# The first batch's attention ahead of the loop: own PSUM banks per step, grouped loads, the gate ga folded in, values' low parts by way of DRAM, the logits in a bank of their own

## The chip, the cores and the metric

One core of a Trainium2 chip runs the whole kernel. Its engines are TensorE (PE in the rows; PEld is its weight load), VectorE (DVE), ScalarE (ACT), GpSimd (POOL) and SyncE (SP, which issues DMAs here). The metric is the device time of one execution in microseconds; shorter is better.

## What is computed

A transformer block over x of 4 batches x 1024 tokens x 128 channels, cut here to its core:

```python
mod = (silu(c) @ wmod).reshape(B, 6, 1, 128)
sa, ca, ga, sb, cb, gb = (mod[:, i] for i in range(6))
ga = (2 * (ga >= 0) - 1) * maximum(abs(ga), 0.25)      # gb likewise
h = layernorm(x) * (1 + ca) + sa
x = x + ga * attn(h)          # linear attention, 16 heads of 8, plus a convolution of 3 taps
h = layernorm(x) * (1 + cb) + sb
x = x + gb * ffn(h)           # 8 heads of 64, 8 experts, causal softmax attention
# attn(h): q, k = elu(h @ W_qk.T + b_qk) + 1, split in two
#   z = 1 / (q . mean(k) + 1e-6) per head;  kv = rope(k).T @ h / n per head
#   rope(q) @ kv * z  +  conv3(h) + lepe_b
# ffn(h): gates = sigmoid(h @ w_gate); one expert of 8 chosen per token and head;
#   values = gate * (h @ value_experts[chosen]); causal softmax attention over them;
#   output_experts[chosen] @ (gate * result), summed over the heads
```

## The kernel before, in words

Every engine has its own instruction stream, written out by hand, and semaphores order them. Tokens lie on 128 partitions in T = 8 tiles, or channels lie on partitions with 1024 tokens along a row. PSUM has 8 banks of 512 columns.

**Ahead of the loop** (the "stretch before the loop") all inputs are loaded over SP's queue, and the attention of batch 0 runs alone; its steps carry the same names on each engine (`x_turned`, `h_turned`, `keys`, `queries`, `keys_values`, `rotated`, `rotated_back`, `attended`, `conv_turned`, `x1_turned`). All those steps on PE share banks 6 and 7, so each waits until the step before has been read out. ScalarE's first operation (L443) waits for ten loads; PE then forms the modulation vector (L888) and ga along rows (L890); DVE clamps gb and ga (L838 to L842), picks batch 0's modulation (`modb`), casts constants to bf16 (L851 to L854) and clears `q_hm` and `k_l1` (L857 to L860). ScalarE writes the modulated h to `hT` (L450), channels on partitions; PE turns it (L900) into `hn`, tokens on partitions. L916 and L919 are the keys' bias and product, L926 the queries, L932 keys times values, L938 and L943 two rotations, L945 the denominators, L953 the attention's product. DVE adds attention and turned convolution (L663), multiplies by ga (L666) and adds x (L669): this is x1. Its variance (L592 to L598), POOL's power -0.5 (`deviation`, L371), DVE's normalisation (L603, eight passes) and ScalarE's scaling (L476) give the second h, in an upper part rounded to the fast matmul type (`h2_hi`) and a rest (`h2_lo`, L681). PE projects queries and keys of two of the four pairs of heads (L972).

**Each batch of the loop** starts with the gate logits (L1063, in bank 2, after a wait for the batch before to leave that bank: `out_ready`), from which DVE works out the chosen experts (L686 to L696). The value products follow, three matmuls each for (token tile, expert) (L1080 to L1082: upper times upper, upper times the values' rest `v_lo`, rest times upper) in banks n % 4; ScalarE copies the first expert's (L522), DVE puts the others in under a mask (L734). Then come 8 heads of scores, exp and values (L999 to L1056). The last part of a batch multiplies the heads' outputs by the chosen output experts: 32 steps n, in each of which DVE forms a masked operand z (L801) and PE multiplies it (L1153, banks 0 and 1). After n = 1, 5, 9, ... PE spreads the next head's expert numbers over the partitions (L1127, `spread_experts`), for which it waits until the four z of that head are made. Four z buffers go round. Between these steps the next batch's attention runs: dictionaries `between` on PE and on DVE say after which n each of its steps comes. `turn_pair` on PE turns the heads' outputs `o_sb` (four times, counted by `oT_ps`, the last after n = 18).

**The values' rest** `v_lo` = v_exp - `v_hi` is kept in `p_rounded`, a buffer that the scores overwrite in every batch. So SP loads v_exp again for each batch (L337, L348, after `att_ps`), and POOL subtracts anew (L377, eight operations; four ahead of and four behind `deviation(1)` at a boundary).

## Time and profile before

| | us |
|---|---|
| median of the runs | 1115.74 |
| lowest and highest of three | 1114.22, 1118.15 |
| the profiled execution | 1106.66 |
| its span, first to last instruction | 1104.9 |
| busy in it: PE, DVE, ACT, POOL | 1035.1, 747.2, 422.9, 183.2 |

All durations and starting times come from the profiled execution; times of rows count from the start of its span. Busy times are sums over the whole span and hide that its stages have different limits: they are read by stretch. A timeline row gives start, duration from the first to the last of its merged instructions, engine, line, operation, tile written and tiles read, count, and in brackets the idle time of the engine ahead of it with what ended it. A matmul in float32 shows as two records, so x16 of L1063 are eight matmuls.

### The profile page before, as it was taken

The page shows a single profiled execution, that of the slowest core. Times are in us where ns is not written, and L with a number is a line of the kernel's source. Part 1 is how long each engine was busy: PE and PEld are TensorE (multiplying, and loading weights), DVE is VectorE, ACT ScalarE, POOL GpSimd, SP SyncE. Part 2 cuts the span into 40 slices and gives each one's busy share as a digit, 9 for nine tenths or more (in the row PEclk, how much of TensorE's full clock was granted, in tenths as well). Part 3 has the DMA queues.
Part 4 walks back from the last instruction along what each step waited for, and adds up shares of the span by engine and source line. Part 5 has one row for each costly group of instructions (what it writes and reads, how often), then busy time and mean ns, then how long its engine had stood idle before and what let it go on. Part 6 is the DMA issues. An engine that isn't in the chain of part 4 may idle for free.

```text
span 1104.9 us, 23070 instructions
## 1 busy us (share of the span) xinstructions
PE 1035.1 (94%) x8548; PEld 724.3 (66%) x8548; DVE 747.2 (68%) x1253; ACT 422.9 (38%) x533; POOL 183.2 (17%) x114
## 2 busy tenths in 40 slices
PE   5659999999999989999999999999999998999997
PEld 3447768884537767877545776888553776887643
DVE  5358956656686885665686896665669698565463
ACT  1333245554215225544413324555411522654420
POOL 0040231100040132100032023110004114110000
PEclk9969999999999999999998999999999999999999
DMA  6020000000200000000020000000010000000000
GB/s 244 17 79 1 2 2 2 3 2 1 77 19 22 1 1 3 2 2 2 1 96 21 1 2 2 2 3 2 1 72 5 20 2 2 2 2 3 1 1 19
DMA packets 11391, 20.44 MB, mean 19 GB/s; under 512 B 1297, under 2 KB 9874, under 8 KB 10514
## 3 DMA queue, kind: packets, MB, share of 16 engines
q1 hardware_dynamic: 11282, 18.93, 4.8%
q8 instruction: 76, 1.25, 0.4%
q14 instruction: 33, 0.27, 0.1%
HBM read 16.70 MB, written 2.10 MB: 17 GB/s over the span
## 4 chain that ended last, share of the span: by engine, by line
PE 82%; issue 9%; DVE 6%; ACT 2%; POOL 1%; DMA 0%; DVEq 0%; ACTq 0%; POOLq 0%
PE PS L1153 17%; PE PS L1033 15%; PE PS L1056 13%; PE PS L999 7%; PE PS L1080 5%; PE PS L1082 5%; PE PS L1081 5%; PE PS L972 4%; PE PS L900 3%; PE PS L1006 1%; PE PS L1127 1%; PE PS L1042 1%; DVE v_sb L734 1%; DVE qk L801 1%; DVE m L702 1%
## 5 line engine op out<-in xcount | busy, mean ns | idle before, releaser
L539 ACT ACTIVATE p_sb<-PS 128x1024 f32<-128x1024 f32 (+7 forms) x256 | 155.2, 648 | 236.4 <-PE PS L1042 235.8
L1153 PE MATMUL PS<-qk,o_w 128*128 128x512 f32 x512 | 236.6, 608 | 0.4 <-DVE o_sb L755 0.4
L702 DVE TENSOR_REDUCE m<-PS 128x1 f32<-128x640 f32 (+7 forms) x256 | 183.7, 749 | 65.8 <-PE PS L1006 65.6
L801 DVE SCALAR_TENSOR_TENSOR qk<-PS,cst,qk 128x1024 f32<-128x1024 f32 x128 | 158.7, 1278 | 54.3 <-PE PS L1127 42.4
L1056 PE MATMUL PS<-v_sb,p_sb 128*64 128x65 f32 x4608 | 166.7, 225 | 0.0
L1153 PEld LDWEIGHTS PS<-qk,o_w 128*128 128x128 f32 x512 | 94.0, 192 | 107.8 <-issue 103.4
L734 DVE COPY_PREDICATED v_sb<-p_sb,PS 128x512 f32<-128x512 uint32 x224 | 153.4, 734 | 14.2 <-PE PS L1082 13.5
L1056 PEld LDWEIGHTS PS<-v_sb,p_sb 128*64 128x64 f32 x4608 | 146.2, 138 | 16.8 <-issue 2.4
L1033 PE MATMUL PS<-q_hl,k_hh 128*128 128x512 f32 (+3 forms) x384 | 126.4, 383 | 9.2 <-DVE v_sb L734 5.6
L389 POOL TENSOR_TENSOR k_l<-qk,k_hh 64x1024 fp32r<-64x1024 f32 x32 | 75.9, 2372 | 233.8 <-PE PS L1042 232.5
L1080 PE MATMUL PS<-v_hi,h_hi 128*128 128x512 f32 x256 | 108.7, 425 | 0.3
L1033 PE MATMUL PS<-q_hm,k_l 128*128 128x512 f32 (+3 forms) x384 | 107.6, 346 | 0.0
L999 PE MATMUL PS<-k_hh,q_hl 128*128 128x512 f32 (+3 forms) x384 | 102.9, 362 | 2.1 <-DVE m L702 2.1
L1082 PE MATMUL PS<-v_hi,p_rounded 128*128 128x512 f32 x256 | 101.9, 398 | 0.0
L1081 PE MATMUL PS<-p_rounded,h_hi 128*128 128x512 f32 x256 | 101.6, 397 | 0.0
L377 POOL TENSOR_TENSOR p_rounded<-p_sb,v_hi 128x512 fp32r<-128x512 f32 x32 | 46.4, 1481 | 205.5 <-DMA p_sb<-v_exp 203.3
L1033 PEld LDWEIGHTS PS<-q_hm,k_l 128*128 128x128 f32 x384 | 72.4, 189 | 11.3
L488 ACT ACTIVATE qk<-PS 64x1024 f32<-64x1024 f32 x32 | 32.6, 1018 | 118.6 <-PE PS L900 118.2
L407 POOL TENSOR_TENSOR v_sb<-v_sb,gate 128x512 f32<-128x512 f32 x32 | 41.1, 1295 | 217.5 <-DVE v_sb L734 217.5
L1033 PEld LDWEIGHTS PS<-q_hl,k_hh 128*128 128x128 f32 x384 | 62.5, 189 | 20.2 <-issue 9.0
L999 PEld LDWEIGHTS PS<-k_hh,q_hl 128*128 128x128 f32 x384 | 64.9, 190 | 13.9 <-DVE m L702 4.0
L507 ACT ACTIVATE qk<-PS 128x1024 f32<-128x1024 f32 x32 | 32.9, 1027 | 89.5 <-PE PS L972 89.5
(149 smaller groups left out, 1123.7 us busy)
## 6 DMA issues: line engine op xcount, KB each, us to landing
p_sb<-v_exp SPq DMA_DIRECT2D x4, 2048.0 KB, 7.8
x_sb<-x SPq DMA_DIRECT2D x4, 512.0 KB, 4.0
qk<-v_exp SPq DMA_DIRECT2D x1, 2048.0 KB, 9.3
o_w<-o_exp SPq DMA_DIRECT2D x1, 2048.0 KB, 13.7
out<-v_sb SPq DMA_DIRECT2D x4, 512.0 KB, 3.0
qk<-consts SPq DMA_DIRECT2D x1, 640.0 KB
q_hm<-mrow SPq DMA_DIRECT2D x32, 4.0 KB
qk<-w_mod SPq DMA_DIRECT2D x1, 384.0 KB
```

Of the source, the lines that this page charges most:

```text
L389: nc.gpsimd.tensor_tensor(k_l1[own(h), h % 2, :], qk[own(h), 1, h // 2, :], k_hh[own(h), h % 3, :].bitcast(f32), ALU.subtract).then_inc(k_ ...
L539: nc.scalar.activation(p_sb[:, h % 2, P_AT[j]:P_AT[j + 1]], src, ACT.Exp, scale=SCALE).then_inc(prob_ready, 1)
L702: v.tensor_reduce(m8[:, h % 2, t:t + 1], max_slot(h, t)[:, 0:128 * (t + 1)], AX.X, ALU.max).then_inc(max_ready, 1)
L734: v.copy_predicated(v_sb[:, t, :, 0:K], pick, tiles(bank(n % 4), K)).then_inc(val_picked, 1)
L801: v.scalar_tensor_tensor(z[:, n % 4, :], bank(4, 2), const("expert_of")[:, c:c + 1], oT[:, h % 4, :], ALU.is_equal, ALU.mult).then_inc(z_r ...
L999: mm(dst[:, at:to], q, k_hh[:, h % 3, at:to], start=True, stop=True)
L1033: mm(dst[:, at - off:to - off], k[:, j * 128:(j + 1) * 128], q[:, at:to], start=start, stop=True, skip_group_check=not start)
L1056: last = mm(dst[q:q + 64], p_sb[:, h % 2, at + q:at + q + 64], v_sb[:, j, h, :], start=j == 0, stop=j == i)
L1080: mm(bank(n % 4), hi, v_hi[:, e, :], start=True, stop=False)
L1081: mm(bank(n % 4), hi, v_lo[:, e, :], start=False, stop=False)
L1082: mm(bank(n % 4), lo, v_hi[:, e, :], start=False, stop=True).then_inc(val_ps, 1)
L1153: last = mm(bank(i), o_w[:, n, :], z[:, n % 4, i * 512:(i + 1) * 512], start=n == 0, stop=n == H * EC - 1)
```

## The change

- **Loads** are counted in groups: c alone, the six small ones that the attention needs, the three projections and value weights, the rest; w_mod is issued from ScalarE's queue.
- **Modulation** comes ahead of the first normalisation on DVE; ga is clamped as part of the vector (both gates at once) and turned into rows by four PE transposes.
- **ga** is folded into the convolution's weights and bias (`lwb_ga`) and into the copy of `kvz`; x1 is then x plus the turned convolution (`residual`), plus the attention (`residual_2`). In the loop's `between` on DVE one step goes, and variance and normalisation come one n earlier.
- **Banks:** ahead of the loop the keys take banks 4 and 5, the turned h and convolution 0 and 1, keys times values 2, the rotations 3 and 2.
- **Clearing** of `q_hm` and `k_l1` goes from DVE to POOL, at its start.
- **v_lo** is worked out once, by POOL ahead of the loop, from the v_exp already loaded; it shares the place of `o_sb`. SP stores it to a DRAM tensor `v_lower` and loads it again for each next batch after the fourth `turn_pair`. POOL's subtractions at the boundaries go. DVE enters the loop only after the store, ScalarE only after POOL's last subtraction.
- **Logits** go to bank 0, the values to banks (n + 1) % 4; the wait for `out_ready` moves behind the logits, to n = 1. Logits and denominators are issued as two matmuls of 64 output rows each.

Its core:

```diff
-DVE_STEPS = 49
+DVE_STEPS = 48
...
-        o_sb = sb("o_sb", [128, T, H, K])
+        o_sb, v_lo = in_one_place("o_sb", [128, T, H, K], f32, "v_lo", [C, E, H * K], f32r)
+        v_lower = nc.dram_tensor("v_lower", [C, E, H * K], f32).ap()
...
+        def value_slot(n):
+            return bank((n + 1) % 4)
...
+            sp.dma_start(cT_sb[:], c_t).then_inc(c_loaded, 16)
             sp.dma_start(x_sb[:], x_v[0, :, :, :]).then_inc(x_loaded, 16)
...
+            for dst, src in ((cst[:], consts[:, 0:kept]), (wqk_sb[:], w_qk_t), (lwb_sb[:, 0:3], lepe_w),
+                             (lwb_sb[:, 3:4], lepe_b), (bq_sb[:], b_q), (bk_sb[:], b_k)):
+                sp.dma_start(dst, src).then_inc(cst_loaded, 16)
+            for dst, src in ((w_once[0], w_q), (w_once[1], w_k), (v_once, v_exp)):
                 sp.dma_start(dst, src).then_inc(proj_loaded, 16)
+            for dst, src in ((cst_once, consts[:, kept:]), (wg_sb[:], w_gate)):
+                sp.dma_start(dst, src).then_inc(once_loaded, 16)
+            sp.dma_start(o_w[:], o_exp).then_inc(o_loaded, 16)
 
             upto = Counts(sp)
-            sp.wait_ge(att_ps, upto(att_ps, 1))
-            sp.dma_start(v_again, v_exp).then_inc(v_loaded_again, 16)
+            sp.wait_ge(v_lo_ready, 16)
+            sp.dma_start(v_lower, v_lo[:].bitcast(f32)).then_inc(v_lo_stored, 16)
+            sp.wait_ge(v_lo_stored, 16)
             sp.wait_ge(x1_ready, upto(x1_ready, 1))
             sp.dma_start(x_sb[:], x_v[1, :, :, :]).then_inc(x_loaded, 16)
...
                 if again:
-                    sp.wait_ge(att_ps, upto(att_ps, 2))
-                    sp.dma_start(v_again, v_exp).then_inc(v_loaded_again, 16)
+                    sp.wait_ge(oT_ps, upto(oT_ps, HP))
+                    sp.dma_start(v_lo[:].bitcast(f32), v_lower).then_inc(v_lo_ready, 16)
...
-                pool.wait_ge(v_loaded_again, upto(v_loaded_again, 16))
                 for e in experts:
-                    nc.gpsimd.tensor_tensor(v_lo[:, e, :], v_again[:, e, :], v_hi[:, e, :].bitcast(f32),
-                                            ALU.subtract).then_inc(v_lo_ready, 1)
+                    nc.gpsimd.tensor_tensor(v_lo[:, e, :], v_once[:, e, :], v_hi[:, e, :].bitcast(f32),
+                                            ALU.subtract).then_inc(v_lo_ready, 16 // E)
...
                     deviation(0)
-                    lower_values(range(E // 2))
                     deviation(1)
-                    lower_values(range(E // 2, E))
...
+            nc.gpsimd.memset(q_hm[:].bitcast(f32), 0.0).then_inc(zeros_ready, 1)
+            nc.gpsimd.memset(k_l1[:].bitcast(f32), 0.0).then_inc(zeros_ready, 1)
+            pool.wait_ge(zeros_ready, 2)
+            for h in range(2):
+                nc.gpsimd.memset(k_l1[other(h).start:other(h).start + 1, h, :].bitcast(f32), 1.0).then_inc(zeros_ready, 1)
+                pool.wait_ge(zeros_ready, 3 + h)
             deviation(0)
             pool.wait_ge(w_hi_ready, 1)
             for i in range(2):
                 nc.gpsimd.tensor_tensor(w_lo[:, i, :], w_once[i], w_hi[:, i, :].bitcast(f32),
                                         ALU.subtract).then_inc(w_lo_ready, 1)
+            pool.wait_ge(v_hi_ready, 1)
+            lower_values(range(E // 2))
+            pool.wait_ge(v_hi_ready, 2)
+            lower_values(range(E // 2, E))
             deviation(1)
-            pool.wait_ge(v_hi_ready, 1)
             pool.wait_ge(xn_ready, upto(xn_ready, 2 * T))
-            lower_values(range(E))
             keep_x1()
...
+            nc.scalar.dma_start(wmod_sb, w_mod).then_inc(wmod_loaded, 16)
+            act.wait_ge(c_loaded, 16)
...
+            def upper_values(experts):
+                nc.scalar.activation(v_hi[:, experts, :], v_once[:, experts, :], ACT.Copy).then_inc(v_hi_ready, 1)
+
             modulated()
-            h_natural()
-            exp_keys()
+            exp_keys(4)
+            h_natural(0)
             exp_queries()
-            act.wait_ge(proj_loaded, 16 * 4)
+            act.wait_ge(proj_loaded, 16 * 3)
             nc.scalar.activation(w_hi[:, 0, :], w_once[0], ACT.Copy)
             nc.scalar.activation(w_hi[:, 1, :], w_once[1], ACT.Copy).then_inc(w_hi_ready, 1)
-            nc.scalar.activation(v_hi[:], v_once, ACT.Copy).then_inc(v_hi_ready, 1)
+            upper_values(slice(0, E // 2))
+            upper_values(slice(E // 2, E))
             modulated_2()
+            act.wait_ge(v_lo_ready, 16)
...
-                dve.sem_inc(mod_picked, 1)
+                v.tensor_scalar(lwb_ga[:], lwb_sb[:], modb[:, MOD_GA:MOD_GA + 1], None, ALU.mult).then_inc(mod_picked, 1)
...
-                v.tensor_copy(kvz[:, 0:C], bank(6)[:, 0:C]).then_inc(rrkv_ready, 1)
+                v.tensor_tensor(kvz[:, 0:C], bank(at)[:, 0:C],
+                                ga_row[:, bass.ds(nb, 1), :].rearrange("p b c -> p (b c)"),
+                                ALU.mult).then_inc(rrkv_ready, 1)
...
-            def residual():
+            def residual(first=6):
+
                 dve.wait_ge(conv_ps, upto(conv_ps, 1))
-                link(v.tensor_tensor(att[:], att[:], tiles(bank(6, 2)), ALU.add))
-
-            def residual_2(nb):
-                link(v.tensor_tensor(att[:], att[:], ga_row[:, bass.ds(nb, 1), :].broadcast_to([128, T, C]), ALU.mult))
-
-            def residual_3():
-                v.tensor_tensor(x1_next[:], att[:], x_sb[:], ALU.add).then_inc(x1_ready, 1)
+                link(v.tensor_tensor(x1_next[:], x_sb[:], tiles(bank(first, 2)), ALU.add))
+
+            def residual_2():
+                dve.wait_ge(att_ready, upto(att_ready, 1))
+                v.tensor_tensor(x1_next[:], x1_next[:], att[:], ALU.add).then_inc(x1_ready, 1)
...
-                           17: [rotated_back], 19: [attended], 21: [residual], 22: [lambda: residual_2(b + 1)],
-                           23: [residual_3], 25: [residual_stats], 27: [second_norm]}
+                           17: [lambda: rotated_back(b + 1)], 19: [attended], 21: [residual], 22: [residual_2],
+                           24: [residual_stats], 26: [second_norm]}
...
+            h_edges()
             dve.wait_ge(silu_exp_ready, 1)
             link(v.tensor_scalar(sig_sb[:], sig_sb[:], 1.0, None, ALU.add))
             link(v.reciprocal(sig_sb[:], sig_sb[:]))
             v.tensor_tensor(silu_sb[:], sig_sb[:], cT_sb[:], ALU.mult).then_inc(silu_ready, 1)
-            first_norm_2()
-
...
+            dve.wait_ge(x_loaded, upto(x_loaded, 16))
+            variances(x_sb)
+            dve.wait_ge(cst_loaded, 16 * 6)
+            v.tensor_scalar(bq1_sb[:], bq_sb[:], 1.0, None, ALU.add)
+            v.tensor_scalar(bqm_sb[:], bq_sb[:], -1.0, None, ALU.mult)
             dve.wait_ge(mod_ps_ready, 1)
             link(v.tensor_copy(mod_sb[:].rearrange("p m b -> p (m b)"), bank(2)[:, 0:6 * B]))
             for m in (MOD_CA, MOD_CB):
                 link(v.tensor_scalar(mod_sb[:, m, :], mod_sb[:, m, :], 1.0, None, ALU.add))
-            clamp(mod_sb[:, MOD_GB, :], sign_sb[:, 0:B])
+            gates = mod_sb[:, MOD_GA:MOD_GB + 1:MOD_GB - MOD_GA, :]
+            link(v.tensor_scalar(sign_sb, gates, 0.0, 2.0, ALU.is_ge, ALU.mult))
+            link(v.tensor_scalar(sign_sb, sign_sb, -1.0, None, ALU.add))
+            link(v.tensor_tensor(gates, gates, sign_sb, ALU.mult))
+            link(v.tensor_scalar(gates, gates, 0.25, None, ALU.max))
+            link(v.tensor_tensor(gates, gates, sign_sb, ALU.mult))
+            dve.sem_inc(mod_ready, 1)
             link(v.tensor_copy(modb[:], mod_sb[:, :, 0]))
-            dve.sem_inc(mod_picked, 1)
+            v.tensor_scalar(lwb_ga[:], lwb_sb[:], modb[:, MOD_GA:MOD_GA + 1], None, ALU.mult).then_inc(mod_picked, 1)
+            first_norm_2()
+            convolved()
+            keys(4)
+            dve.wait_ge(ga_ps, 1)
+            link(v.tensor_copy(ga_row[:].rearrange("p b c -> p (b c)"), bank(3)))
+            residual(0)
+            queries()
+            dve.wait_ge(once_loaded, 16 * 2)
+            keys_values(2)
             v.tensor_copy(ident_b[:], ident)
+            rotated(3)
             v.tensor_copy(causal_b[:], const("causal"))
+            rotated_back(0, 2)
             v.tensor_copy(causal_tb[:], const("causal_t"))
             v.tensor_copy(row_of_b[:], const("row_of", H))
...
             attended()
-            residual()
-            residual_2(0)
-            residual_3()
+            residual_2()
             residual_stats()
             second_norm()
             lower_h2()
+            dve.wait_ge(zeros_ready, 4)
+            dve.wait_ge(v_lo_stored, 16)
...
-                pe.wait_ge(k_ready, upto(k_ready, 1))
+            def queries(first_batch=False):
+                if not first_batch:
+                    pe.wait_ge(k_ready, upto(k_ready, 1))
                 for i in range(2):
...
                 for t in range(T):
-                    last = mm(bank(7)[:, t * LH:(t + 1) * LH], qT[:, t * 128:(t + 1) * 128], kvz[:, C:C + LH],
-                              start=True, stop=True)
+                    for q in range(0, 128, 64):
+                        last = mm(bank(at + 1)[q:q + 64, t * LH:(t + 1) * LH], qT[:, t * 128 + q:t * 128 + q + 64],
+                                  kvz[:, C:C + LH], start=True, stop=True)
...
-                pe.wait_ge(out_ready, upto(out_ready, 0))
                 for t in range(T):
-                    last = mm(bank(2)[:, t * H * E:(t + 1) * H * E], h2T[:, t * 128:(t + 1) * 128], wg_sb[:],
-                              start=True, stop=True)
+                    for q in range(0, 128, 64):
+                        last = mm(bank(0)[q:q + 64, t * H * E:(t + 1) * H * E], h2T[:, t * 128 + q:t * 128 + q + 64],
+                                  wg_sb[:], start=True, stop=True)
                 last.then_inc(logit_ps, 1)
                 for n, (t, e) in enumerate(VALUE_ORDER):
-                    if n == 2:
+                    if n == 1:
+                        pe.wait_ge(out_ready, upto(out_ready, 0))
+                    if n == 3:
                         pe.wait_ge(top_ready, upto(top_ready, 1))
                     if n >= 4:
                         t4, e4 = VALUE_ORDER[n - 4]
...
                             pe.wait_ge(val_picked, upto(val_picked, PICKS[n - 3]))
                         else:
                             pe.wait_ge(val_first, upto(val_first, t4 + 1))
-                    if t == 0:
-                        pe.wait_ge(v_lo_ready, upto(v_lo_ready, e + 1))
-                        if e == 0:
-                            pe.wait_ge(h2_lo_ready, upto(h2_lo_ready, 1))
+                    if n == 0:
+                        pe.wait_ge(v_lo_ready, upto(v_lo_ready, 16))
+                        pe.wait_ge(h2_lo_ready, upto(h2_lo_ready, 1))
                     hi, lo = (part[:, t * 128:(t + 1) * 128] for part in (h2_hi, h2_lo))
-                    mm(bank(n % 4), hi, v_hi[:, e, :], start=True, stop=False)
-                    mm(bank(n % 4), hi, v_lo[:, e, :], start=False, stop=False)
-                    mm(bank(n % 4), lo, v_hi[:, e, :], start=False, stop=True).then_inc(val_ps, 1)
+                    mm(value_slot(n), hi, v_hi[:, e, :], start=True, stop=False)
+                    mm(value_slot(n), hi, v_lo[:, e, :], start=False, stop=False)
+                    mm(value_slot(n), lo, v_hi[:, e, :], start=False, stop=True).then_inc(val_ps, 1)
...
-            for step in (x_turned, h_turned, keys, queries, keys_values, rotated, rotated_back, attended, conv_turned,
-                         x1_turned):
-                step()
+            pe.wait_ge(silu_ready, 1)
+            pe.wait_ge(wmod_loaded, 16)
+            for m in range(6):
+                last = mm(bank(2)[:, m * B:(m + 1) * B], wmod_view(m), silu_sb[:], start=True, stop=True)
+            last.then_inc(mod_ps_ready, 1)
+            pe.wait_ge(cst_loaded, 16 * 6)
+            x_turned()
+            for i in range(2):
+                key_bias(i, 4)
+            pe.wait_ge(mod_ready, 1)
+            for i in range(B):
+                last = nc.tensor.transpose(bank(3)[:, i * C:(i + 1) * C],
+                                           mod_sb[:, MOD_GA, i:i + 1].broadcast_to([C, 128]), ident)
+            last.then_inc(ga_ps, 1)
+            pe.wait_ge(hT_ready, upto(hT_ready, 1))
+            for n in range(T):
+                last = key_tile(n, 4)
+            last.then_inc(k_ps, 1)
+            h_turned(0)
+            queries(first_batch=True)
+            conv_turned(0)
+            keys_values(2)
+            rotated(3)
+            rotated_back(2)
+            attended()
+            x1_turned()
             pe.wait_ge(w_lo_ready, 2)
+            pe.wait_ge(o_loaded, 16)
```

## Rows read from the trace of the kernel before

**Rows 1.** Stages: window, us; busy PE, PEld, DVE, ACT, POOL; granted clock, DMA, GB/s.
```profile
20.00:40.00 20.00, 12.71 (x28) 6.17 (x27) 9.20 (x13) 5.85 (x8) 0.00 (x0) 1.00 0.00 2
```

**Rows 2.** Timeline of PE before the loop: start, us, operation, [idle before].
```profile
10.80 2.72 PE L888 MATMUL PS<-silu_sb,qk 128*128 128x4 f32 x12 [10.80 <-DVE silu_sb L833]
...
18.88 1.97 PE L900 MATMUL PS<-cst,hT 128*128 128x128 f32 x8 [1.74 <-ACT hT L450]
21.96 2.07 PE L916 MATMUL PS<-bk_sb,ones_sb 1*128 1x512 f32 x2 [1.11 <-ACT v_sb L459]
23.96 2.08 PE L919 MATMUL PS<-wqk_sb,hT 128*128 128x128 f32 x8
...
33.50 3.78 PE L926 MATMUL PS<-hT,wqk_sb 128*128 128x512 f32 x4 [3.46 <-DVE p_sb L624]
40.90 3.81 PE L932 MATMUL PS<-v_sb,p_sb 128*128 128x129 f32 x16 [3.61 <-DVE p_sb L628]
...
49.07 3.50 PE L953 MATMUL PS<-kvz,p_sb 128*128 128x128 f32 x16 [0.82 <-DVE den L644]
...
75.59 2.13 PE L1063 MATMUL PS<-wg_sb,p_sb 128*128 128x64 f32 x16
```

**Rows 3.** The page, DMA issues: tensor, queue, count, size, us to landing.
```profile
x_sb<-x SPq DMA_DIRECT2D x4, 512.0 KB, 4.0
...
out<-v_sb SPq DMA_DIRECT2D x4, 512.0 KB, 3.0
```

**Rows 4.** Timeline of ACT before the loop.
```profile
9.93 0.20 ACT L443 ACTIVATE sig_sb<-cT_sb 128x4 f32<-128x4 f32 x1 [7.91 <-DMA wg_sb<-w_gate]
17.62 1.21 ACT L450 ACTIVATE hT<-PS,modb 128x1024 f32<-128x1024 f32 x1 [7.49 <-DVEq L850]
```

**Rows 5.** Timeline of PE at the first batch boundary.
```profile
267.67 1.99 PE L926 MATMUL PS<-hT,wqk_sb 128*128 128x512 f32 x4
...
287.79 1.86 PE L945 MATMUL PS<-kvz,p_sb 128*128 128x16 f32 x16
...
308.15 0.60 PE L1127 MATMUL PS<-selT_all,row_of_b 8*128 8x512 bf16 x2 [0.41 <-DVE qk L801]
...
317.53 0.60 PE L1127 MATMUL PS<-selT_all,row_of_b 8*128 8x512 bf16 x2 [1.71 <-DVE qk L801]
318.06 3.47 PE L1153 MATMUL PS<-qk,o_w 128*128 128x512 f32 x4
...
337.51 2.44 PE L1063 MATMUL PS<-wg_sb,p_sb 128*128 128x64 f32 x16 [1.97 <-issue]
```

**Rows 6.** Timeline of DVE before the loop.
```profile
15.47 0.18 DVE L845 COPY mod_sb<-PS 128x24 f32<-128x24 f32 x1 [2.65 <-PE PS L890]
...
57.59 1.23 DVE L669 TENSOR_TENSOR p_sb<-p_sb,x_sb 128x1024 f32<-128x1024 f32 x1
...
63.25 2.14 DVE L603 TENSOR_SCALAR p_sb<-p_sb,mv,rstd 128x128 f32<-128x128 f32 x8 [1.75 <-POOL rstd L371]
```

**Rows 7.** Timeline of POOL before the loop and at the first boundary.
```profile
40.64 2.50 POOL L427 TENSOR_TENSOR w_lo<-qk,w_hi 128x512 fp32r<-128x512 f32 x2 [31.45 <-ACT w_hi L566]
...
65.47 10.85 POOL L377 TENSOR_TENSOR p_rounded<-p_sb,v_hi 128x512 fp32r<-128x512 f32 x8 [2.25 <-DVE p_sb L603]
76.27 1.03 POOL L395 COPY x_sb<-p_sb 128x1024 f32<-128x1024 f32 x1
...
304.34 6.92 POOL L377 TENSOR_TENSOR p_rounded<-p_sb,v_hi 128x512 fp32r<-128x512 f32 x4 [67.62 <-DMA p_sb<-v_exp]
```

**Rows 8.** Timeline of DVE at the first batch boundary.
```profile
308.01 2.12 DVE L669 TENSOR_TENSOR p_sb<-p_sb,x_sb 128x1024 f32<-128x1024 f32 x1
...
317.39 5.39 DVE L603 TENSOR_SCALAR p_sb<-p_sb,mv,rstd 128x128 f32<-128x128 f32 x8
```

**Rows 9.** The page, costliest groups: count, busy us, mean ns, idle before.
```profile
L801 DVE SCALAR_TENSOR_TENSOR qk<-PS,cst,qk 128x1024 f32<-128x1024 f32 x128 | 158.7, 1278 | 54.3 <-PE PS L1127 42.4
L1056 PE MATMUL PS<-v_sb,p_sb 128*64 128x65 f32 x4608 | 166.7, 225 | 0.0
```

145 lines of the change are left out of this document (61 added, 84 removed).

## The prediction

> **What bounds the kernel now.** I read the table of stages first, then each engine's timeline where the change works. In the four batches TensorE (PE) is busy nearly all of the time, but from 20 to 40 us only 12.71 of 20 us [rows 1]. That lies in the stretch before the batch loop, where the first batch's attention runs alone: the loop's first logits matmul starts at 75.59 [rows 2], and everything behind it is the four batches. The change rewrites this stretch, so its price is read from the waits there. x takes 4.0 us to land [rows 3], yet ScalarE's first operation waits until 9.93 for the last of ten loads, and the modulated h is begun only at 17.62, after a wait of 7.49 [rows 4], because the modulation vector is worked out behind those loads. VectorE (DVE) then clears buffers ahead of the keys, and each step of the attention waits for the one before it to free banks 6 and 7. PE also runs slowly: the queries' product takes 3.78 us here [rows 2] and 1.99 in the loop [rows 5]. That is the ratio of 1.2 to 2.4 GHz, although the granted clock reads 1.00 for this early part [rows 1]; I let the matmul times decide.
>
> **The stretch before the loop, step by step.**
> Modulation: w_mod comes over ScalarE's queue now, and c first over SP's. With x's 4.0 us to land [rows 3] and an issue at about 2 us (an estimate), w_mod is there at 6; the bounds are 4.0 and the ten loads' 9.93. Six matmuls, 2.72 [rows 2], give 8.8. DVE's short operations up to h took 2.15, from 15.47 [rows 6] to 17.62 [rows 4]; one more at 0.2 gives 11.1. The variance of x and POOL's power for it run beside. Normalising takes 2.14 [rows 6] and now stands behind the modulation on DVE; the last transpose follows by 0.25 (1.97 for eight [rows 2]). h begins at 13.6 and not at 17.62.
> Keys: behind the transposes PE does two bias matmuls (2.07 each), four transposes for ga (1.0) and the key tiles (2 x 2.08) [rows 2]: 13.5 + 4.1 + 1.0 + 4.2 = 22.8. The bias hides the wait for h. The matmuls of ga and ten small operations on its row leave; DVE's clearing goes to POOL.
> Then no PE step waits for a bank: transposes of h (1.97), queries (3.78), transposes of conv (1.97) and keys times values (3.81) [rows 2] go back to back. That is 11.5 at the low clock and about half at the high one. PE has no break there, so I take 8.5: queries end at 27.1, keys times values at 31.3.
> Rotations and denominators: from the end of keys times values (40.90 + 3.81) to the start of attended (49.07) lay 4.4 us [rows 2], in which DVE also did both convolution operations. These come earlier now, and casts to bf16 come in. Between 3.4 and 4.4 I take 3.9: 35.2. Attended takes 3.50 [rows 2] at the low clock: 38.7. DVE then has two passes of 1.23 in place of four (57.59 is one [rows 6]): 41.2. From the end of that one at 58.82 to the normalisation at 63.25, less its wait of 1.75 for POOL, the variance took 2.7 [rows 6]: 43.9.
> POOL: its power for the second norm is moved **behind the eight subtractions** for v_lo. These wait for ScalarE, which ends the exp of the queries two passes of 1.21 [rows 4] after 27.1 and then copies w_hi, about one pass more: 30.6. POOL's two subtractions for w_lo (2.50) and eight for v_lo (10.85) [rows 7] end at 44.0. The two paths meet. With 6.92 for four [rows 7] it would be 46.9, with the 1.25 of w_lo's 43.1. The power and its hand-over take 1.75: 45.7. From the second norm (63.25 [rows 6]) to the logits (75.59 [rows 2]) I carry 12.3 unchanged: the loop's logits start at **58.0, earlier by 17.6**.
>
> Two costs are set at nothing there. The store of v_lo to DRAM (2 MB, from 44.0) holds DVE's entry into the loop, but DVE has nothing to do before the logits end at 60. 512 KB took 3.0 us out [rows 3]; four times that is 12, over at 56. The cover is gone at 16 us of store. SP's load of x for the next batch stands behind it and has a whole batch of time. POOL's two memsets of 2048 columns and two of 1024 must end before its first power, at about 8 us. At the copy's 1.03 per 1024 [rows 7] they take 6.2; at the subtractions' 1.36 per 512 (10.85 / 8 [rows 7]) 16.3. A memset reads no second input and is nearest to the copy: 6.2.
> What POOL does beside DVE costs both. With POOL at work, DVE's addition took 2.12 and not 1.23, and eight normalising passes 5.39 and not 2.14 [rows 6, 8]. The Trainium skill (SBUF — State Buffer, "Who interferes with whom") says that the lock on the shared ports bites DVE operations with two SBUF inputs or in a two-port mode, for a whole instruction. By that rule the casts, one small multiplication and the last residual of the new stretch can each be held for one subtraction, and the sum would be about 5 us worse. The addition's row bears the rule out.
> [...]
>
> **At each of the three batch boundaries.** POOL's subtractions leave (v_lo is reloaded), and ga's multiplication of 1024 columns goes into a copy of 128. But variance and normalisation on DVE move forward by one z, and the normalisation now stands ahead of the 28th z. PE's last spread waits for just that z; it waited 1.71 at 317.53 [rows 5]. After: the spread before it starts at 307.8 and not at 308.15 (its wait of 0.41 goes [rows 5]). Then come z (1.28 [rows 9]), variance (2.7), two z, normalising at the undisturbed 2.14 [rows 6], z, and 0.4 of hand-overs: 318.2. That is 0.7 **later**. The next output product ran at the low clock (3.47 [rows 5]) and will again. The transposes of x1, held before until 317.39 + 5.39 [rows 8], wait for nothing: 318.8 + 3.5 + 1.0 to 2.0 is 323.3 to 324.3 against about 323.0. I take +0.6.
> Denominators and logits are issued in halves of 64 columns. Half-wide matmuls take 166.7 / 4608 = 0.036 us each in the values' product [rows 9], so 32 take 1.2 where the 16 whole ones took 1.86 [rows 5] and 2.13 [rows 2]. Between nothing and -1.6 I take half, -0.8. The logits' own bank gains nothing: the wait of 1.97 ahead of them is put down to issue and not to the output [rows 5]. The reload of v_lo is issued after the last transposes of o, some 35 us before its use, and x for the next batch comes behind it on SP. A boundary is thus -0.2 (from -1.3 to +1.3), three are -0.6, and the first batch's logits give -0.4.
>
> **Sum.** -17.6 - 0.6 - 0.4 = -18.6. The profiled execution took 1106.66 (a span of 1104.9 and 1.76 around it): 1088.1. The median of the runs, 1115.74, lies 9.1 above it, and I carry that difference: **1097**.
>
> **Rivals.**
> POOL sets the end of the stretch. Either the memsets run at the two-input rate, the first power ends at 18 and h comes 6.8 later; or subtractions and DVE's operations block each other, 2.9 for the 46.9 above and the casts besides. For it: the contended rows [rows 7, 8]. Against it: most of DVE's operations there read PSUM, and z, which does too, kept its time [rows 9]. Taking the dearer, the gain is 11: 1104. Chance 0.18.
> PE's clock rises early and the halves pay in full. With the loop's 1.99 for the queries [rows 5] all up to POOL comes 2 earlier, subtractions at 1.25 [rows 7] give 1, and boundaries at -1.3 give 3: about -24, 1092. Against it: PE waits between short steps. Chance 0.17.
> **Slower.** The normalisation ahead of the 28th z, at the last spread of each boundary: if it still takes 5.39 [rows 8], and the longer wait keeps PE at the low clock for one product more (1.7, half of 3.47 [rows 5]), a boundary costs 3.3 + 1.7 + 0.7 and what follows on PE another product's 1.7, in all 7: three cost 21 against 17.6 gained, 1119. It decides from 5.9 a boundary. Against it: POOL no longer works then. Chance 0.03.
> The loop doesn't begin earlier: the store of v_lo takes far over 16 us and DVE enters late; at 33 us nothing is gained. Against it: the store of the output [rows 3]. About 1114, chance 0.04.
>
> **How the numbers follow.** The forecast, 0.58, spans 1093 to 1101. The range of 8 in 10 reaches to the first two rivals and the bounds of the unknown prices: 1089 to 1108. A measurement of this kernel can tell about 0.3% (3.3 us) from no change. Faster by more are the forecast and the first two rivals, 0.93; within it is most of the store's case, 0.03; slower 0.04.
>
> **What would show it.** In the new profile: h begun near 13.6, logits from 58, and POOL's power directly behind its last subtraction. A PE wait of 2 to 3 us before the last spread of each boundary, with POOL idle. 32 halves in 1.2 us. I am wrong if POOL's first power ends later than 11, if DVE's first operation in the loop waits for a DMA, or if a boundary moves by more than 1.3.

## The result, and the profile after

| us | before | after |
|---|---|---|
| median of four runs | 1114.98 | 1080.43 |
| lowest and highest | 1113.08, 1118.15 | 1079.46, 1084.87 |
| profiled execution, and its span | 1106.66, 1104.9 | 1079.94, 1078.1 |
| logits start, batch by batch | 75.59, 337.51, 600.38, 861.22 | 54.49, 316.60, 576.52, 834.77 |

The ratio is 0.9695, with a 95% interval from 0.9659 to 0.9731: faster by 34.5 us between the medians. The prediction said 1097, and 1089 to 1108: the sign was right, the time lies below the range.

The last line of the table divides the kernel. The part ahead of the loop is shorter by 21.1 us (75.59 - 54.49); the loop took 1029.3 (1104.9 - 75.59) and takes 1023.6. The profiled execution of before (1106.66) lies below all four of its timed runs. A second profile of before (under the experiments) has logits at 74.75 and a span of 1112.2, one of after 55.06 and 1078.7. The means of two profiles each are 75.2 and 54.8 ahead of the loop and 1033.4 and 1023.6 in it: **-20.4 ahead of the loop, -9.8 in it**. Predicted were -17.6 and -1.0.

PE ahead of the loop, in the timeline of after (start, us, operation, count, idle before); it answers to [rows 2]:

```profile
5.12 2.72 PE L1210 MATMUL PS<-silu_sb,qk 128*128 128x4 f32 x12 [5.12 <-DVE silu_sb L853]
...
13.55 3.77 PE L925 MATMUL PS<-bk_sb,ones_sb 1*128 1x512 f32 x4
...
18.16 3.62 PE L928 MATMUL PS<-wqk_sb,hT 128*128 128x128 f32 x16
21.57 1.52 PE L911 MATMUL PS<-cst,hT 128*128 128x128 f32 x8
22.93 1.88 PE L943 MATMUL PS<-hT,wqk_sb 128*128 128x512 f32 x4
24.99 1.06 PE L911 MATMUL PS<-cst,p_sb 128*128 128x128 f32 x8 [0.17 <-ACT v_sb L476]
25.89 1.95 PE L953 MATMUL PS<-v_sb,p_sb 128*128 128x129 f32 x16
...
31.88 2.93 PE L977 MATMUL PS<-kvz,p_sb 128*128 128x128 f32 x16 [0.48 <-DVE den L669]
...
54.49 1.15 PE L1090 MATMUL PS<-wg_sb,p_sb 128*64 128x64 f32 x32
```

From 13.55 to 27.84 PE has one wait, 0.17. The eight transposes of h from 21.57 take 1.52, between the 1.97 that [rows 2] show for them at the low clock and the 1.06 of the next eight: the clock rose within them, near 22.5, and stayed up. The queries behind them take 1.88, where [rows 2] show 3.78. The four products from 21.57 (h, queries, convolution, keys times values) take 6.3.

The modulated h on ACT [rows 4], and the second norm on POOL and DVE [rows 6, 7]:

```profile
13.74 1.21 ACT L467 ACTIVATE hT<-PS,modb 128x1024 f32<-128x1024 f32 x1 [9.72 <-PE PS L911]
```
```profile
1.09 1.80 POOL L432 MEMSET q_hm<- 128x2048 f32 x1 [0.65 <-POOLq L1286]
...
8.58 1.64 POOL L382 TENSOR_TENSOR rstd<-ve,half_sb 128x8 f32<-128x8 f32 x1 [1.94 <-DVE ve L620]
...
30.71 11.25 POOL L387 TENSOR_TENSOR v_lo<-qk,v_hi 128x512 fp32r<-128x512 f32 x8
42.07 1.64 POOL L382 TENSOR_TENSOR rstd<-ve,half_sb 128x8 f32<-128x8 f32 x1
```
```profile
33.20 1.77 DVE L886 CAST row_of_b<-qk 8x1024 bf16<-8x1024 f32 x1
...
36.13 2.26 DVE L693 TENSOR_TENSOR p_sb<-p_sb 128x1024 f32<-128x1024 f32 x1
...
40.90 1.08 DVE L620 TENSOR_SCALAR ve<-mv 128x8 f32<-128x8 f32 x1
43.74 2.14 DVE L625 TENSOR_SCALAR p_sb<-p_sb,mv,rstd 128x128 f32<-128x128 f32 x8 [1.75 <-POOL rstd L382]
48.77 1.23 DVE L705 TENSOR_TENSOR p_rounded<-p_sb,h_hi 128x1024 fp32r<-128x1024 f32 x1 [2.89 <-ACT h_hi L497]
55.69 0.69 DVE L710 TENSOR_SCALAR p_sb<-PS 128x512 f32<-128x512 f32 x1 [5.69 <-PE PS L1090]
```

POOL's subtractions end at 41.96 and DVE's variance at 41.98: the two paths meet, as forecast (44.0 and 43.9), 2 us earlier. DVE's first operation in the loop (55.69) waits for PE's logits and not for the store.

The first boundary on PE, and the row behind the loop's jump (where PE goes back to the start of the loop; the fourth batch stands behind the loop, so there are two jumps), in the timeline of after [rows 5]:

```profile
285.44 0.60 PE L1155 MATMUL PS<-selT_all,row_of_b 8*128 8x512 bf16 x2
...
295.78 1.03 PE L1155 MATMUL PS<-selT_all,row_of_b 8*128 8x512 bf16 x2 [2.46 <-DVE qk L825]
296.74 3.78 PE L1181 MATMUL PS<-qk,o_w 128*128 128x512 f32 x4
300.31 1.92 PE L911 MATMUL PS<-cst,p_sb 128*128 128x128 f32 x8
...
316.60 1.15 PE L1090 MATMUL PS<-wg_sb,p_sb 128*64 128x64 f32 x32 [1.83 <-issue]
```

The wait ahead of the last spread is longer (2.46 for 1.71), and the product behind it again runs at the low clock. At the jump the wait is as long as before (1.83 for 1.97), yet the logits take 1.15 and not 2.44. The view by windows shows what lies behind it (window, us; busy PE, PEld, DVE, ACT, POOL; granted clock, DMA share, GB/s); first before, then after:

```profile
338.00:344.00 6.00, 6.00 (x27) 5.16 (x27) 3.84 (x7) 2.51 (x4) 0.00 (x0) 0.72 0.04 10
```
```profile
315.00:321.00 6.00, 4.40 (x46) 3.74 (x47) 3.06 (x5) 3.62 (x5) 0.85 (x1) 1.00 0.31 91
```

In the kernel before, the clock fell to its lower level (1.2 of 2.4 GHz) behind the jump, 0.72 on average over these 6 us. In the kernel after it stays at 1.00. In what follows, a stretch at the lower level is called a fall.

### The profile page after: what moved, and what is told of

It reads as the page before. It is cut to its first block, busy times and chain, and to the rows that moved or that the text cites. A ratio compares the mean times of both kernels' runs of the same rounds, so it can differ in the third digit from the quotient of the medians.

```text
span 1078.1 us, 23261 instructions
## 1 busy us (share of the span) xinstructions
PE 1019.8 (95%) x8672; PEld 710.7 (66%) x8672; DVE 725.9 (67%) x1244; ACT 422.9 (39%) x534; POOL 153.7 (14%) x94
## 4 chain that ended last, share of the span: by engine, by line
PE 84%; DVE 6%; issue 4%; ACT 3%; POOL 1%; DMA 1%; DVEq 0%; ACTq 0%; SPq 0%; POOLq 0%
PE PS L1181 19%; PE PS L1060 15%; PE PS L1083 13%; PE PS L1026 7%; PE PS L1108 5%; PE PS L1110 5%; PE PS L1109 5%; PE PS L911 4%; PE PS L999 3%; PE PS L1155 2%; PE PS L1069 1%; PE PS L1033 1%; DVE v_sb L758 1%; DVE m L726 1%; POOL v_lo L387 1%
## 5 line engine op out<-in xcount | busy, mean ns | idle before, releaser
L1060 PE MATMUL PS<-q_hl,k_hh 128*128 128x512 f32 (+3 forms) x384 | 126.4, 383 | 10.2 <-DVE v_sb L758 5.6
L1060 PE MATMUL PS<-q_hm,k_l 128*128 128x512 f32 (+3 forms) x384 | 107.6, 346 | 0.0
L1109 PE MATMUL PS<-v_lo,h_hi 128*128 128x512 f32 x256 | 100.7, 393 | 0.0
L1060 PEld LDWEIGHTS PS<-q_hm,k_l 128*128 128x128 f32 x384 | 72.4, 189 | 11.3
L1060 PEld LDWEIGHTS PS<-q_hl,k_hh 128*128 128x128 f32 x384 | 62.5, 189 | 21.4 <-issue 10.3
L776 DVE RECIPROCAL rden<-PS 128x4 f32<-128x4 f32 x64 | 11.3, 177 | 70.5 <-PE PS L1083 70.5
```

The source lines that it names most:

```text
L1060: mm(dst[:, at - off:to - off], k[:, j * 128:(j + 1) * 128], q[:, at:to], start=start, stop=True, skip_group_check=not start)
L1109: mm(value_slot(n), hi, v_lo[:, e, :], start=False, stop=False)
```

## The experiments

All were timed together with the kernel before on the same chip; a ratio is to that, with its 95% interval. Three sets on three chips have medians of before of 1110.5, 1112.2 and 1111.7, so ratios are compared across sets. "After" is the changed kernel.

**The same two kernels again.** The question is how far one profile stands for its kernel.

> The kernel before, unchanged, for a second profile. The two profiled executions account for only 26.8 of the 34.5 us between the medians. Theory: the first profile of before (1106.66) lies some 8 us below its usual execution, because PE's clock rose at luckier places; a second profile then has a span near 1112, a granted clock under 0.981, and its extra time in matmuls that run at the low clock. Rival: the profile is typical and the timed executions of before carry a cost that no profile shows; then the second profile is again near 1106 while the median stays near 1115.

> The changed kernel, unchanged, on the chip of the next three. Theory (it is less exposed to falls of PE's clock than the kernel before, whose executions spread over 13 us): median 1080, spread 6 us at most, span of the profile within 3 us of 1078.1. Rival (the same luck as before's, only seen four times): spread of 10 us or more.

Before again: 1111.44 (12 runs from 1105.39 to 1118.61), ratio 1.0008 [0.9981, 1.0035]. After again: 1081.93 (1079.74 to 1085.40), 0.9734 [0.9708, 0.9759]. One kernel thus spreads over 13 us by itself, where after spreads over 6. In the first profile of before PE stands at the low clock for some 17 us of the loop, at five places, in the second for some 31, at eight; the loop takes 1029.3 and 1037.4. At half the clock the queries took about twice as long (3.78 for 1.99 [rows 2, 5]), so 14 us more at it are an estimated 7, and the loops differ by 8.1. Each profile of after has three falls in the loop. For the timed runs the same is not shown: their mean granted clocks, which are on record, do not order their times (1105.39 at 0.970, 1111.33 at 0.994, 1115.01 at 0.990, 1118.61 at 0.972). The view by windows of the second profile, its early part and its loop:

```profile
20.00:45.00 25.00, 16.32 (x42) 9.70 (x42) 10.72 (x17) 9.79 (x9) 2.50 (x2) 0.52 0.00 0
...
74.80:1112.20 1037.40, 1002.33 (x8409) 697.96 (x8407) 711.51 (x1154) 405.96 (x518) 166.79 (x99) 0.98 0.03 11
```

The first line shows the early part, for which [rows 1] gave 1.00: in this execution it was 0.52, and so the matmul times of [rows 2], long as at the low clock, were the better guide there.

**Halves taken back** (`whole`). Logits and denominators again as eight whole matmuls each.

```diff
-                    for q in range(0, 128, 64):
-                        last = mm(bank(0)[q:q + 64, t * H * E:(t + 1) * H * E], h2T[:, t * 128 + q:t * 128 + q + 64],
-                                  wg_sb[:], start=True, stop=True)
+                    last = mm(bank(0)[:, t * H * E:(t + 1) * H * E], h2T[:, t * 128:(t + 1) * 128], wg_sb[:],
+                              start=True, stop=True)
...
```

> The changed kernel with logits and denominators issued as eight whole matmuls each again, all else as changed. Theory (halves are what brings the loop's share): the four logits' stretches lose 1.0 to 1.9 us each, as the two profiles differ there, and the four denominators 0.75 each: 8 us slower than the changed kernel, near 1088. Rival (the earlier start of the logits' stretch comes from the bank, not from the halves): 3 us slower at most.

1089.52, ratio 0.9812 [0.9778, 0.9846]. Against 0.9734 on after, the halves are worth about 8.7 us (0.0078 of 1111). PE's timeline and the window behind the jump:

```profile
315.08 2.25 PE L1088 MATMUL PS<-wg_sb,p_sb 128*128 128x64 f32 x16 [1.85 <-issue]
```
```profile
315.00:321.00 6.00, 5.92 (x27) 5.17 (x28) 3.46 (x6) 2.54 (x4) 0.00 (x0) 0.72 0.17 49
```

A wait of 1.85, as in after (1.83); with whole matmuls behind it the clock falls, with halves it does not. The profiles of all runs bear this out: behind the two jumps, where PE waits 1.27 to 1.97, the clock falls at eight of ten with whole logits (five profiles) and at none of eighteen with halves (nine profiles). So the halves bring their own length and also keep the clock.

**The boundary's order.** In `old_order` the variance and the normalisation go back to n = 25 and 27; in `late_norm` they go to 23 and 27, so that the 28th z stands ahead of the normalisation, and PE turns x1 after n = 27.

```diff
-                           24: [residual_stats], 26: [second_norm]}
+                           25: [residual_stats], 27: [second_norm]}
```
```diff
-                           24: [residual_stats], 26: [second_norm]}
+                           23: [residual_stats], 27: [second_norm]}
...
-                           13: rotated_back, 16: attended, 18: conv_turned, 26: x1_turned}
+                           13: rotated_back, 16: attended, 18: conv_turned, 27: x1_turned}
```

> The changed kernel with the boundary's variance after n = 25 and its normalisation after n = 27 on DVE, as before the change; the transposes of x1 on PE stay after n = 26. Theory (the forward move by one z costs what the prediction put on it): the wait before the last spread falls from 2.45 to 0.8, as in the kernel with v_dram alone, each boundary gains 1.7 to 3.4: near 1072. Rival (the transposes of x1 wait for the normalisation instead, and the sum stays): within 2 us of 1080.

> The changed kernel with the boundary's variance on DVE after n = 23 and its normalisation after n = 27, and x1_turned on PE after n = 27. Theory (the wait of 2.45 us before the last spread is the normalisation ahead of the 28th z): the wait falls under 0.5, the output product behind it runs at the high clock (1.8 instead of 3.6 us), and each of three boundaries gains 3 to 4: 9 to 12 us faster than the changed kernel, near 1070. Rival (the wait only moves to the transposes of x1, which then wait for the normalisation): within 2 us of the changed kernel.

`old_order`: 1067.81, ratio 0.9609 [0.9584, 0.9634], 14 us less than after on the same chip. `late_norm`: 1065.28, 0.9593 [0.9561, 0.9626]; a second measurement on another chip gave 1066.24, 0.9594 [0.9566, 0.9623]. Both gained more than expected. PE of `old_order` at the first boundary:

```profile
294.53 0.60 PE L1155 MATMUL PS<-selT_all,row_of_b 8*128 8x512 bf16 x2 [0.62 <-DVE qk L825]
295.06 1.98 PE L1181 MATMUL PS<-qk,o_w 128*128 128x512 f32 x4
296.88 1.04 PE L911 MATMUL PS<-cst,p_sb 128*128 128x128 f32 x8
```

Against after the wait gives 1.84 (2.46 - 0.62), the product 1.80 (3.78 - 1.98) and the transposes 0.88 (1.92 - 1.04): 4.5 at this boundary. At the other two boundaries of after the product and the transposes are less slow (3.56 and 1.20, 3.59 and 1.04), which makes 3.6 and 3.4, so 11.5 at three. From logits to logits `old_order` takes 256.56, 255.93 and 254.66, after again 260.45, 260.09 and 259.93: 13.3 in all. The wait costs itself (5.5 of the 11.5) and the slow clock costs as much again. The loop of `old_order`, by windows, shows no other loss of clock:

```profile
55.10:1065.60 1010.50, 981.78 (x8521) 685.04 (x8520) 694.88 (x1154) 405.90 (x518) 130.14 (x73) 1.00 0.03 11
```

> The kernel with the late normalisation once more, on the chip of the others, for the comparison: 1065 within 2 us, and again no wait of PE before the last spread.

The median was the 1066.24 above. PE's timeline shows the last spread without a wait in all three boundaries; the first:

```profile
295.31 0.60 PE L1155 MATMUL PS<-selT_all,row_of_b 8*128 8x512 bf16 x2
```

**The DRAM scratch alone** (`v_dram`): before, with `v_lo` worked out once, stored and loaded again, and nothing else of the change.

```diff
-        o_sb = sb("o_sb", [128, T, H, K])
+        o_sb, v_lo = in_one_place("o_sb", [128, T, H, K], f32, "v_lo", [C, E, H * K], f32r)
+        v_lower = nc.dram_tensor("v_lower", [C, E, H * K], f32).ap()
...
-                    lower_values(range(E // 2))
                     deviation(1)
-                    lower_values(range(E // 2, E))
```

> The kernel before with one part of the change: v_lo worked out once from the first load of v_exp, kept in the place of o_sb, stored to DRAM and reloaded for each next batch; POOL subtracts nothing at the boundaries. Theory (POOL's subtractions cost DVE its speed at the boundaries): DVE's last addition falls from 2.1 to 1.23 and the normalisation from 5.4 to 2.14, the wait before the last spread from 1.7 to about 0.5, and a boundary gains 2 to 3 us, 6 to 9 in all: near 1107. The stretch before the loop stays within 1 us. Rival (PE is the bound there and the contention was hidden): within 2 us of the kernel before.

1097.77, ratio 0.9891 [0.9856, 0.9925]: 12.8 us, and not 6 to 9. PE's and DVE's timelines at the first boundary:

```profile
317.48 0.60 PE L1126 MATMUL PS<-selT_all,row_of_b 8*128 8x512 bf16 x2 [0.81 <-DVE qk L800]
318.01 1.98 PE L1152 MATMUL PS<-qk,o_w 128*128 128x512 f32 x4
319.83 1.04 PE L900 MATMUL PS<-cst,p_sb 128*128 128x128 f32 x8
```
```profile
317.34 2.13 DVE L602 TENSOR_SCALAR p_sb<-p_sb,mv,rstd 128x128 f32<-128x128 f32 x8
```

The normalisation takes 2.13 where it took 5.39 beside POOL [rows 8], and the wait is 0.81 and not 1.71. The logits start at 74.91, so the gain is in the loop. The waits bear out what was expected. What the expectation left out is PE's clock behind the wait: the product takes 1.98 and not 3.47 [rows 5], the transposes 1.04 and not 1.85. From the spread before the last one to the product behind the transposes each of the three boundaries takes 11.7, where before took 14.85: 9.4 of the 12.8. The other 3.4 are open. Fewer falls elsewhere are not shown for them: this profile has four away from the last spreads and the jumps, the two of before none and three.

**Entry of the stretch before the loop.** `late_loads` lets ScalarE's first operation wait for all ten loads; `old_waits` puts back the queries' wait for the keys and lets keys times values wait for `qT_ready`.

```diff
             act.wait_ge(c_loaded, 16)
+            act.wait_ge(cst_loaded, 16 * 6)
+            act.wait_ge(wmod_loaded, 16)
+            act.wait_ge(once_loaded, 16 * 2)
```
```diff
                     pe.wait_ge(hn_ready, upto(hn_ready, 1))
+                    pe.wait_ge(qT_ready, upto(qT_ready, 1))
...
-            queries(first_batch=True)
+            queries()
```

> The changed kernel, but ScalarE's first operation waits again for all ten small loads, issued ahead of the large ones as before. Theory (PE does its work in order, so a later modulation delays everything up to the loop): h begins near 18.4 instead of 13.74 and the loop's logits 4.7 later, near 59: 1085. Rival (the bias matmuls and ga's transposes are moved into the gap, or POOL's subtractions set the end): 2 us at most.

> The changed kernel, but before the loop PE's queries wait for the keys to be read (k_ready) and keys times values for the queries (qT_ready), as they had to in shared banks. Theory (the banks of their own are worth what DVE and ScalarE need in between): queries end near 27.2 instead of 24.8, keys times values near 32.8 instead of 27.8; the logits start 4 to 6 later, near 59.5: 1085. Rival (POOL's chain, which hangs on the queries alone, binds): 2.4 later, 1082.5.

`late_loads`: 1085.80, ratio 0.9772 [0.9744, 0.9801], logits at 60.08, which is 5.0 later than in after again (4.7 expected). `old_waits`: 1088.44, 0.9780 [0.9754, 0.9807], logits at 62.62, 7.6 later (4 to 6 expected). Its PE timeline shows why that is more than the waits:

```profile
25.03 3.38 PE L943 MATMUL PS<-hT,wqk_sb 128*128 128x512 f32 x4 [2.59 <-DVE p_sb L646]
...
32.12 3.78 PE L954 MATMUL PS<-v_sb,p_sb 128*128 128x129 f32 x16 [2.83 <-DVE p_sb L650]
```

The two waits are 5.4, and both products are back near the times of [rows 2], together 3.3 us longer than the 1.88 and 1.95 of after. PE's clock is lost with the waits.

**POOL and the store.** `early_upper` is `late_norm` with ScalarE's w_hi and v_hi ahead of the keys' exp, so that POOL starts earlier. `three_stores` is after with the store issued three times, and DVE waiting for the last.

```diff
             act.wait_ge(proj_loaded, 16 * 3)
...
             upper_values(slice(E // 2, E))
+            exp_keys(4)
+            h_natural(0)
+            exp_queries()
             modulated_2()
```
```diff
-            sp.dma_start(v_lower, v_lo[:].bitcast(f32)).then_inc(v_lo_stored, 16)
-            sp.wait_ge(v_lo_stored, 16)
+            for i in range(3):
+                sp.dma_start(v_lower, v_lo[:].bitcast(f32)).then_inc(v_lo_stored, 16)
+                sp.wait_ge(v_lo_stored, 16 * (i + 1))
```

> The kernel with the late normalisation (1065.3), and before the loop ScalarE rounds w_hi and v_hi ahead of the keys' exp, where it has 5.6 us to spare, so that POOL's subtractions end near 32 instead of 42. Theory (beside them DVE's last residual took 2.26 and not 1.23, the variance's last operation 1.08 and not 0.17): the second norm starts near 41.8 instead of 43.7, the logits 2 earlier, 1063. Rival (ScalarE delays the keys by as much, or the time before the second norm is PE's): no change.

> The changed kernel, but v_lo is stored to DRAM three times, one after the other, before DVE may enter the loop. One store takes 6.2 us from 41.98, DVE's first operation in the loop begins at 55.7. Theory (one store is covered and the cover is some 13 us of store): three end near 61.5, DVE starts 5.9 late and so does what follows from the experts' choice: 4 to 6 us slower, near 1086. Rival (the values' stretch is bound by PE, which goes on meanwhile): 2 us at most.

`early_upper`: 1064.85, ratio 0.9588 [0.9559, 0.9617], no difference from `late_norm`'s 0.9594. POOL ends 11 us earlier and the second norm starts at the same 43.74:

```profile
20.90 9.87 POOL L387 TENSOR_TENSOR v_lo<-qk,v_hi 128x512 fp32r<-128x512 f32 x8
```
```profile
29.50 1.36 DVE L881 CAST ident_b<-cst 128x128 bf16<-128x128 f32 x1
...
38.08 1.23 DVE L693 TENSOR_TENSOR p_sb<-p_sb 128x1024 f32<-128x1024 f32 x1
...
43.74 2.14 DVE L625 TENSOR_SCALAR p_sb<-p_sb,mv,rstd 128x128 f32<-128x128 f32 x8 [1.76 <-POOL rstd L382]
```

The last residual is undisturbed (1.23 for 2.26), but a cast is now held up between keys times values and the rotation (1.36 for 0.21), and attended is slower for the longer wait. The contention moved to another place on DVE.

`three_stores`: 1086.23 (1080.59 to 1086.56), ratio 0.9760 [0.9719, 0.9802]. Its interval overlaps after's, so its time alone shows nothing; DVE's timeline does:

```profile
61.36 0.69 DVE L711 TENSOR_SCALAR p_sb<-PS 128x512 f32<-128x512 f32 x1 [10.90 <-DMA v_lower<-v_lo]
```

The third store is issued 12.4 us behind the first, and DVE enters at 61.36 and not at 55.69: of 12.4 only 5.7 come through, so the single store has some 7 us in hand.

**Both effects at once** (`order_whole_logits`): `old_order` with whole logits.

> The changed kernel with variance and normalisation of the boundary after n = 25 and 27, as before the change, and the logits as eight whole matmuls (denominators stay halves). Compared with the same order and halves (1067.8, no fall of PE's clock in the loop). Theory (halves pay twice, by 0.9 us of their own in each of four places, and because PE's clock then does not fall behind the wait at the loop's jump): 5 to 7 us slower, near 1074, with the clock at its low level behind at least one of the two jumps. Rival (only their own time counts): 3.6 slower, 1071.4, clock level throughout.

1072.55, ratio 0.9651 [0.9622, 0.9680], 0.0042 or 4.7 us above `old_order`, whose interval it still touches; it lies between the two expectations. Behind the second of the two jumps the clock fell; PE there, by timeline and window:

```profile
569.13 2.00 PE L1089 MATMUL PS<-wg_sb,p_sb 128*128 128x64 f32 x16 [1.41 <-issue]
```
```profile
569.00:576.00 7.00, 6.87 (x31) 5.82 (x32) 4.50 (x9) 4.21 (x6) 0.00 (x0) 0.76 0.22 65
```

The logits' own length explains about 3.4 (0.85, four times). What is left is small, and fits one such fall better than one at every jump.

## Why the prediction was right, and where it failed

The total, the profiled execution of before to that of after, is -26.7 against -18.6 predicted; by the means of two profiles -30.2. The forecast of 1097 lies 16.6 above the median of 1080.43: some 8.1 of that is the sum, mostly the halves and the terms ahead of the loop, and 8.6 is the step from the profile to the median.

**Ahead of the loop, -20.4 for -17.6: mechanism right, three terms too dear.** h begins at 13.74 (13.6), the keys end at 21.8 (22.8), the gap behind keys times values is 4.0 (3.9), the memsets take 5.5 (6.2), the power stands directly behind the last subtraction. `late_loads` and `old_waits` show that the entry and the removed waits are what pays, 5.0 and 7.6. The failing terms:
- "I take 8.5" for four products: 6.3. The step put the rise of the clock at about the middle of the four; it came within the first of them, the transposes of h. "Attended takes 3.50 at the low clock" was 2.93, as it began at the high clock and lost it on the way (0.70 from 32 to 34 us). This was the second rival's first half.
- "I carry 12.3 unchanged": 10.75 from 43.74 to 54.49, and 11.73 in after again. DVE's last subtraction ahead of the loop took 1.97 in before, where POOL worked beside it [rows 7], and takes 1.23 now; a tail is not unchanged where its neighbour leaves. The other 0.8 of the first profile is PE's clock, which rose within the last projections (two matmuls took 1.05 and then 0.62); in after again it rose only at the logits.

```profile
68.28 1.97 DVE L681 TENSOR_TENSOR p_rounded<-p_sb,h_hi 128x1024 fp32r<-128x1024 f32 x1 [2.89 <-ACT h_hi L480]
```
The line is from DVE's timeline of before; its counterpart in after is the one at 48.77.

**POOL as the bound**, the first rival, did not come true: subtractions and variance end together, and with POOL 11 us earlier nothing is gained. The Trainium skill (SBUF — State Buffer, "Who interferes with whom") says that an operation of DVE with two SBUF inputs or in a two-port mode can be held for a whole instruction of POOL; the rows agree: row_of's cast took 1.77 and not 0.67 (as in `early_upper`, with POOL done), the last residual 2.26 and not 1.23, the variance's last operation 1.08 and not 0.17 (at 289.90, without POOL). Each was held for about 1 us, less than one subtraction (11.25 / 8). The two on the path are 1.9 us, where the prediction had worked out 5 by that rule, and they cost nothing by themselves, since POOL's own end lay as late (41.96).

**The store** was hidden, as said: 6.2 us for 12 estimated, and `three_stores` shows the cover to be 7 us more than it needs.

**The boundaries, -9.8 in the loop for -1.0.** The forward move did what was forecast: the last spread starts 10.34 after the one before it (10.4), the wait is 2.46 (2 to 3), the normalisation takes 2.13, the next product is again at the low clock. From that earlier spread to the product behind the transposes, a boundary took 14.85 and takes 16.58, 15.25 and 15.21: 0.4 to 1.7 more. The forecast of +0.6 stood for 1.0 more here and 0.35 less ahead of it.

What failed is the step on halves: "Between nothing and -1.6 I take half, -0.8". The rows priced them in full at 1.2, and they took 1.15. From the logits to the first scores (L1033 in before, L1060 in after) the four batches gain 0.99, 1.93, 1.88 and 0.86 (65.28 to 64.29 in the first), 5.7 in all; three sets of denominators (1.86 to 1.11) give 2.2. That is 7.9 for the 2.8 predicted; with the denominators ahead of the loop, 0.75 more, it is about the 8.7 that `whole` gives. The first and fourth batch have no jump ahead of them; the second and third, where before lost its clock, gain about 1 us more each. By the sign "a boundary moves by more than 1.3" the prediction was wrong as well: from logits to logits the second and third batch of after are 2.9 and 2.6 shorter than in the first profile of before. And the fallen clock was there to be read in before, in the value products behind the logits of [rows 5] (PE's timeline):

```profile
340.29 0.63 PE L1081 MATMUL PS<-p_rounded,h_hi 128*128 128x512 f32 x1
...
342.61 0.39 PE L1081 MATMUL PS<-p_rounded,h_hi 128*128 128x512 f32 x1
```

The same matmul takes 0.63 and, 2.3 us later, 0.39. I asked only whether the logits' own bank takes the wait of 1.97 away. It doesn't; the fall behind the wait goes instead, by the halves.

**The step from the profile to the median** failed too: "lies 9.1 above it, and I carry that difference". That difference is not an overhead which every execution has: the second profile of before took 1113.98, its loop being 8.1 us longer and longer at the low clock. The profile of the changed kernel (1079.94) lies at its median (1080.43), and so 8.6 of the 9.1 went as well. With the sum right, -26.7, the carried difference alone would still have made it 1089. How much of the difference between before's runs is falls of the clock stays open. On the chip of after again the medians differ by 30.3 (1112.22 - 1081.93), close to the -30.2 of the profiles.

What stays open: about 2 to 4 us of the loop's gain, and 3.4 of `v_dram`'s. The second profile of before has three falls away from the last spreads and the jumps, the first and both of after have none; so falls there can be a part of it, but why they come there, and not in every run, was not shown.

The large result is one that the total hides: the step "n = 24 and 26 for 25 and 27" costs 14 us. The prediction weighed it against before, where POOL's disturbance cost as much, and found +0.6 a boundary, which is near what came. But with POOL's subtractions gone the old order would have had the gain that `v_dram` shows. The best version run is `late_norm`: 1065.28 and 1066.24, ratios 0.9593 and 0.9594, some 15 us below the change.

## What to carry to other kernels

Price a wait of TensorE with the work behind it: read the first matmuls after each wait against the same line elsewhere, and if they are twice as long, the wait costs its own length and the time that they lose. When one edit takes a disturbance away, compare the other edits with the kernel as it would be without it, not with the kernel before. Take several profiles, and look at the spread of the runs, before a difference between one profile and the median is carried as a constant.

## What the runs showed of the hardware

- Short waits lower the granted clock in this dense stream. Behind the wait of 2.45 to 2.46 us ahead of the last spread it fell at 16 of 18 boundaries (six profiles), behind 1.70 to 1.71 us at all six of before's, behind 0.62 to 0.81 us at none of nine.
- Whether the clock falls depends also on what stands behind a wait: after 1.83 to 1.85 us of waiting, 32 matmul records of 64 output rows left it at 1.00, 16 of 128 rows had it at 0.72 over the next 6 us.
- Splitting a float32 product by output rows made it shorter: 32 records of 64 output rows took 1.11 us where 16 of 128 rows, the same denominators, took 1.86 [rows 5].
- One kernel's runs span 13 us (1105.39 to 1118.61); with the late normalisation, whose profiles have one fall in the loop, 2.8 us (1064.84 to 1067.61).
- A DMA of 2 MB to DRAM landed in 6.2 us where 512 KB took 3.0: the size is four times, the time twice.
